# Score maxima of head pairs 1 to 3 computed on both row halves of TensorE from copies with exchanged heads, and one more score tile per unit biased by GpSimd in units 2 to 5

## The edit

Two things and a new order of all four engines' lists. First, for pairs 1 to 3 the SyncE queue copies, from SBUF to SBUF, the high parts of the queries (1024 points) and of the second half of the keys (512 points) of each head into the partitions of the other head (`swapped`, in room of `xo` and of pair 0's `qk`). Of the two matmuls of a tile `m`, the one for keys 0 to 511 stays in the head's own partitions, and the one for keys 512 to 1023 runs in the other 64 partitions from the copy. Pair 0 stays as it was. Second, in units 2 to 5 tiles `s` 1, 3 and 5 of eight are biased by GpSimd, where it was tiles 1 and 4. The first `pv` of unit 0 now waits for only that tile of the values that it reads. In the new lists the projections of pair 1 (keys) and pair 2 stand ahead of `s0.0`.

```diff
 PE_ORDER = order("""
-    qkh0.0 qkh1.0 qkh0.1 qk0.0 qk1.0 qk0.1 m0.0 m0.1 m0.2 m0.3 v0 m0.4 m0.5 m0.6 m0.7 v1 ct0 m1.0 m1.1 v2 s0.0 s0.1
-    s0.2 s0.3 m1.2 qkh1.1 m1.3 qk1.1 v3 m1.4 s0.4 m1.5 pv0.0 m1.6 m1.7 pv0.2 s0.5 pv0.1 ct1 s0.6 m2.0 qkh0.2 m2.1
-    qk0.2 s0.7 pv0.3 pv0.5 s1.0 m2.2 pv0.4 s1.1 s1.2 m2.3 m2.4 pv0.6 s1.3 qkh1.2 m2.5 qk1.2 pv0.7 s1.4 pv1.0 m2.6
-    m2.7 s1.5 pv1.2 m3.0 pv1.1 s1.6 ct2 pv1.3 s1.7 m3.1 qkh0.3 m3.2 qk0.3 pv1.5 s2.0 pv1.4 m3.3 s2.1 s2.2 pv1.6 m3.4
-    rb0 m3.5 s2.3 qkh1.3 m3.6 qk1.3 pv1.7 pv2.0 m3.7 s2.4 m4.0 pv2.2 ct3 m4.1 m4.2 s2.5 pv2.1 s2.6 pv2.3 s2.7 m4.3
...
+    qkh0.0 qkh1.0 qkh0.1 qk0.0 qk1.0 qk0.1 m0.0 m0.1 m0.2 m0.3 m0.4 m0.5 m0.6 v0 m0.7 v1 m1.0 qkh1.1 m1.1 qk1.1
+    qkh0.2 qk0.2 ct0 qkh1.2 qk1.2 m1.2 v2 s0.0 s0.1 s0.2 s0.3 m1.3 m1.4 pv0.0 v3 m1.5 s0.4 m1.6 pv0.2 m1.7 s0.5
+    pv0.1 s0.6 ct1 m2.0 pv0.3 m2.1 s0.7 m2.2 pv0.5 pv0.4 m2.3 pv0.6 m2.4 s1.0 s1.1 s1.2 pv0.7 m2.5 s1.3 s1.4 m2.6
+    pv1.0 m2.7 m3.0 pv1.2 pv1.1 ct2 m3.1 s1.5 s1.6 s1.7 pv1.3 m3.2 qkh0.3 m3.3 qk0.3 pv1.5 s2.0 pv1.4 m3.4 s2.1
+    pv1.6 m3.5 m3.6 s2.2 pv1.7 s2.3 qkh1.3 m3.7 qk1.3 s2.4 pv2.0 pv2.2 ct3 m4.0 pv2.1 s2.5 m4.1 pv2.4 m4.2 s2.6 s2.7
...
 POOL_ORDER = order("""
-    s0.1 s0.4 s1.1 s1.4 s2.1 s2.4 s3.1 parts0 s3.4 fold0.0 fold0.1 fold0.2 s4.1 s4.4 parts1 s5.1 parts2 pads s5.4
-    fold1.0 fold1.1 fold1.2 s6.1 parts3 s6.4 parts4 split s7.1 parts5 parts6 s7.4 parts7 rest1.0.0 rest1.1.0""")
+    s0.1 s0.4 s1.1 s1.4 s2.1 s2.3 s2.5 s3.1 parts0 s3.3 s3.5 fold0.0 fold0.1 fold0.2 s4.1 s4.3 parts1 s4.5 pads s5.1
+    parts2 s5.3 s5.5 fold1.0 fold1.1 fold1.2 s6.1 s6.4 parts3 parts4 s7.1 split parts5 parts6 s7.4 parts7 rest1.0.0
+    rest1.1.0""")
...
+    swapped = [None, *(xo[:, p, :].bitcast(F16)[:, 0:3 * HALF] for p in (2, 3)),
+               qk[:, 0, :, :].rearrange("p s n -> p (s n)")[:, 0:3 * HALF]]
...
+    swap_in = [sem(f"swap_in{p}") for p in range(PAIRS)]
...
+        def swap_heads(p):
+
+            sp.wait_ge(S["qh_ready"], 2 * (p + 1))
+            for hh in range(2):
+                to, a = seat(1 - hh), seat(hh)
+                sp.dma_start(swapped[p][to, 0:N], qk[a, p, QH, :]).then_inc(swap_in[p], 16)
+                sp.dma_start(swapped[p][to, N:], qk[a, p, KH, half(1)]).then_inc(swap_in[p], 16)
+
+        swap_heads(1)
+        swap_heads(2)
         next_bias(2)
+        swap_heads(3)
         load_weights(0)
         next_bias(3)
...
             buf, done = taken(pe, ("m", u, n))
             at = N - (f * HT2 + i + 1) * P
+            if n == 0 and p > 0:
+                pe.wait_ge(swap_in[p], 64)
             for e in range(2):
-                last = nc.tensor.matmul(buf[:, half(e)], qk[seat(hh), p, QH, at:at + P], qk[seat(hh), p, KH, half(e)],
-                                        start=True, stop=True)
+                if e == 0 or p == 0:
+                    queries, keys = qk[seat(hh), p, QH, at:at + P], qk[seat(hh), p, KH, half(e)]
+                else:
+                    queries, keys = swapped[p][seat(1 - hh), at:at + P], swapped[p][seat(1 - hh), N:]
+                last = nc.tensor.matmul(buf[:, half(e)], queries, keys, start=True, stop=True)
             last.then_inc(done, 1)
...
-                    read(pe, ("v", NT // 2 - 1))
                 if u >= 2:
                     pe.wait_ge(S["osb_ready"], u - 1)
+            if u == 0:
+                read(pe, ("v", j // 2))
```

More of the change, by code:

```diff
@@ L90 @@
[L90 to L98, removed]
-DVE_ORDER = order("""
[L101 to L111, removed]
@@ L113 @@
-ACT_ORDER = order("""
[L114 to L124, removed]
@@ new lines @@
+    pv2.3 rb0 s3.0 pv2.6 m4.3 s3.1 s3.2 pv2.5 pv2.7 m4.4 s3.3 s3.4 pv3.0 m4.5 m4.6 s3.5 pv3.2 m4.7 pv3.1 s3.6 ct4
+    s3.7 pv3.4 m5.0 m5.1 pv3.3 m5.2 pv3.6 rb1 s4.0 m5.3 pv3.5 s4.1 s4.2 m5.4 pv3.7 m5.5 s4.3 s4.4 pv4.0 s4.5 m5.6
+    pv4.2 m5.7 gsum0 s4.6 pv4.1 ct5 s4.7 rb2 m6.0 pv4.4 m6.1 m6.2 pv4.3 m6.3 pv4.6 s5.0 m6.4 m6.5 pv4.5 s5.1 s5.2
+    pv4.7 m6.6 s5.3 m6.7 pv5.0 lot0 m7.0 s5.4 s5.5 m7.1 pv5.2 m7.2 rb3 pv5.1 ct6 lot1 m7.3 s5.6 lot2 pv5.4 s5.7 lot3
+    m7.4 pv5.3 m7.5 lot4 pv5.6 s6.0 s6.1 m7.6 pv5.5 lot5 s6.2 m7.7 pv5.7 s6.3 s6.4 ct7 pv6.0 s6.5 pv6.2 gsum1 s6.6
@@ new lines @@
+    pv6.1 s6.7 pv6.3 rb4 s7.0 pv6.5 pv6.4 s7.1 pv6.6 s7.2 rb5 pv6.7 s7.3 s7.4 s7.5 pv7.0 lot6 pv7.2 pa0.0 rb6 pa1.0
+    pa2.0 pb0.0 pb1.0 pb2.0 lot7 s7.6 pv7.1 s7.7 mean1.0 lot8 pv7.3 pv7.5 lot9 pv7.4 lot10 pv7.6 pv7.7 var1.0 pa0.1
+    lot11 ot7 rstd1.0 rb7 pa1.1 pa2.1 pb0.1 pb1.1 pb2.1 fa0.0 fa1.0 mean1.1 fa2.0 fa3.0 fa4.0 fa5.0 var1.1 fa6.0
+    fa7.0 rstd1.1 fa8.0 fa9.0 fa10.0 fa11.0 fa0.1 fa1.1 fa2.1 fa3.1 fa4.1 fa5.1 fa6.1 fa7.1 fa8.1 fa9.1 fa10.1
+    fa11.1""")
+DVE_ORDER = order("""
+    qk0.0 qk1.0 m0.0 qk0.1 m0.1 m0.2 m0.3 m0.4 m0.5 m0.6 m0.7 v0 v1 m1.0 m1.1 qk1.1 qk0.2 m1.2 qk1.2 v2 s0.0 s0.2
+    s0.3 m1.3 m1.4 v3 m1.5 m1.6 m1.7 s0.5 s0.6 m2.0 m2.1 m2.2 s0.7 m2.3 m2.4 s1.0 s1.2 m2.5 s1.3 m2.6 m2.7 m3.0 m3.1
+    s1.5 s1.6 s1.7 m3.2 m3.3 qk0.3 s2.0 m3.4 m3.5 m3.6 s2.2 ot0 m3.7 qk1.3 s2.4 m4.0 m4.1 m4.2 s2.6 s2.7 rb0 s3.0
+    m4.3 s3.2 ot1 m4.4 s3.4 m4.5 m4.6 m4.7 s3.6 s3.7 m5.0 m5.1 m5.2 rb1 s4.0 m5.3 ot2 s4.2 m5.4 m5.5 s4.4 rsum0 m5.6
+    gsum0 m5.7 s4.6 s4.7 rb2 m6.0 m6.1 m6.2 m6.3 s5.0 m6.4 m6.5 s5.2 m6.6 m6.7 ot3 m7.0 s5.4 m7.1 m7.2 rb3 m7.3 s5.6
+    s5.7 m7.4 m7.5 ot4 s6.0 m7.6 s6.2 m7.7 s6.3 rsum1 s6.5 gsum1 s6.6 rb4 ot5 s6.7 s7.0 split s7.2 rb5 s7.3 s7.5 ot6
+    pa0.0 rb6 pa1.0 pa2.0 pb0.0 pb1.0 pb2.0 xs1.0 s7.6 s7.7 centre1.0.0 centre1.0.1 centre1.0.2 sq1.0 pa0.1 rstd1.0
+    ot7 norm1.0.0 norm1.0.1 norm1.0.2 rb7 rest1.0.1 pa1.1 rest1.0.2 pa2.1 pb0.1 pb1.1 pb2.1 xs1.1 centre1.1.0
+    centre1.1.1 centre1.1.2 fa0.0 sq1.1 fa1.0 rstd1.1 fa2.0 norm1.1.0 norm1.1.1 norm1.1.2 rest1.1.1 rest1.1.2 fa3.0
+    fa4.0 fa5.0 fa6.0 fa7.0 fa8.0 fa9.0 fa10.0 fa11.0 fa0.1 fa1.1 fa2.1 fa3.1 fa4.1 fa5.1 fa6.1 fa7.1 fa8.1 fa9.1
+    fa10.1 fa11.1""")
@@ new lines @@
+ACT_ORDER = order("""
+    qk0.0 qk1.0 qk0.1 lift qk1.1 ct0 qk0.2 qk1.2 s0.1 e0.0 e0.1 e0.2 e0.3 s0.4 ct1 e0.5 e0.6 e0.4 e0.7 s1.1 e1.0
+    e1.2 s1.4 e1.1 e1.3 ct2 e1.5 e1.4 sums0 e1.6 qk0.3 e1.7 s2.1 e2.0 s2.3 sums1 e2.2 qk1.3 e2.1 ct3 e2.4 s2.5 e2.3
+    e2.6 e2.5 e2.7 e3.0 s3.1 parts0 e3.2 s3.3 e3.1 sums2 s3.5 e3.4 ct4 e3.3 e3.6 e3.7 e3.5 parts1 s4.1 e4.0 s4.3
+    sums3 e4.2 e4.4 s4.5 e4.1 sign0.0 sign0.1 sign0.2 sign0.3 ct5 e4.3 sign0.4 e4.6 sign0.5 sign0.6 e4.5 sign0.7
+    sign0.8 sign0.9 sign0.10 sign0.11 e4.7 s5.1 e5.0 s5.3 parts2 lot0 e5.2 s5.5 e5.1 sums4 e5.4 ct6 lot1 e5.3 lot2
+    e5.6 lot3 e5.7 lot4 e5.5 parts3 s6.1 lot5 e6.0 sums5 e6.2 s6.4 ct7 e6.3 e6.1 e6.5 sign1.0 e6.4 sign1.1 sign1.2
+    sign1.3 sign1.4 e6.6 sign1.5 parts4 sign1.6 e6.7 sign1.7 s7.1 sign1.8 sums6 e7.0 split e7.2 s7.4 parts5 e7.1
+    lot6 e7.5 parts6 e7.4 lot7 e7.3 e7.6 e7.7 square1.0.0 square1.0.1 square1.0.2 lot8 lot9 sums7 lot10 var1.0 lot11
+    high1.0.0 high1.0.1 parts7 high1.0.2 fa0.0 fa1.0 square1.1.0 square1.1.1 square1.1.2 fa2.0 fa3.0 fa4.0 fa5.0
+    var1.1 fa6.0 fa7.0 high1.1.0 high1.1.1 fa8.0 high1.1.2 fa9.0 fa10.0 fa11.0 fa0.1 fa1.1 fa2.1 fa3.1 fa4.1 fa5.1
+    fa6.1 fa7.1 fa8.1 fa9.1 fa10.1 fa11.1""")
```

## The program it belongs to

```python
def _L0_conv_ref(x, qkv_w, qkv_b, proj_w, proj_b, mlp_w1, mlp_b1, mlp_w2, mlp_b2):
    B, C, H, W = (8, 384, 32, 32); NUM_HEADS = 8; HEAD_DIM = C // NUM_HEADS
    tokens = x.reshape(b, c, n).transpose(0, 2, 1)             # n = 1024
    qkv = (tokens @ qkv_w + qkv_b).reshape(b, n, 3, NUM_HEADS, HEAD_DIM)
    q, k, v = jnp.transpose(qkv, (2, 0, 3, 1, 4))
    attn = jnp.einsum('bhnd,bhmd->bhnm', q * scale, k)
    attn = attn + _relative_bias(h, w, mlp_w1, mlp_b1, mlp_w2, mlp_b2)[None]
    attn = jax.nn.softmax(attn, axis=-1)
    out = jnp.einsum('bhnm,bhmd->bhnd', attn, v)
    out = out.transpose(0, 2, 1, 3).reshape(b, n, c) @ proj_w + proj_b
    return out.transpose(0, 2, 1).reshape(b, c, h, w)

# the layer: x = x + attention(ln_c(x)); t = tokens(x); t = t + ffn(ln_t(t))
```

## Where the time went without the edit

| | before |
|---|---|
| median of 3 runs | 360.99 us (360.23 to 384.14) |
| the profiled execution | 360.44 us, span 358.6 us on the slowest core |
| PE, DVE busy | 313.8 us (88%), 274.4 us (77%) |
| ACT, POOL busy | 195.4 us (54%), 105.1 us (29%) |
| `m` matmuls (L667) | 128, mean 380 ns, union 35.2 us |
| `s` matmuls (L685) | 384, mean 382 ns, union 53.1 us |
| granted clock, mean of the slowest core | 0.96 |

### Profiler output for the unedited kernel

How to read it: one execution, slowest core, us unless ns; L and a number is a source line. 1 busy time by engine, 2 the same in 40 slices (tenths; PEclk the granted TensorE clock), 3 DMA queues, 4 the chain that set the end, 5 groups by cost and what they waited for, 6 DMA issues and landing times.

```text
span 358.6 us, 4560 instructions; the slowest of 8 cores (355.6 to 358.6 us)
## 1 busy us (share of the span) xinstructions
PE 313.8 (88%) x1720; PEld 126.0 (35%) x1720; DVE 274.4 (77%) x405; ACT 195.4 (54%) x254; POOL 105.1 (29%) x96
## 2 busy tenths in 40 slices
PE   0559968999999998999899999789999999999960
PEld 0117323442332331232232333134355554544450
DVE  6987777769668676887899889744818776599956
ACT  3646330164454374566688777886562565597030
POOL 6805520022022022088902888164002010000001
PEclk9995998999999999899999999999989999999995
DMA  5919999100000793804973700000000000000004
GB/s 152 242 17 226 238 211 195 7 0 1 2 0 1 163 206 70 260 6 94 206 138 92 240 3 0 1 2 2 0 0 2 0 2 0 1 3 0 0 2 175
DMA packets 11942, 26.51 MB, mean 74 GB/s; under 512 B 6864, under 2 KB 8912, under 8 KB 10896
## 3 DMA queue, kind: packets, MB, share of 16 engines
q1 hardware_dynamic: 9472, 23.96, 28.3%
q10 hardware_dynamic: 2448, 2.26, 2.8%
HBM read 24.47 MB, written 1.70 MB: 73 GB/s over the span
## 4 chain that ended last, share of the span: by engine, by line
PE 61%; DMA 14%; DVE 11%; ACT 7%; issue 4%; SPq 2%; ACTq 1%; DVEq 0%
DMA bias<-tab 12%; PE acc L701 10%; PE ring L796 9%; PE ring L768 9%; PE ring L685 7%; PE ring L635 6%; PE ring L748 5%; PE ring L667 4%; PE ring L655 4%; PE acc L592 2%; DMA bias<-L_conv_mlp_b 2%; DVE ring L1072 2%; ACT xn L923 2%; ACT zp L885 2%; DVE zp L1079 2%
## 5 line engine op out<-in xcount | busy, mean ns | idle before, releaser
L1072 DVE CUSTOM_DVE_ANT_1 ring<-ring,bias 128x1024 f32<-128x1024 f32 x64 | 77.6, 1238 | 11.5 <-PE ring L667 8.6
L885 ACT ACTIVATE zp<-zp 128x1024 f32<-128x1024 f32 x64 | 66.0, 1048 | 24.2 <-DVE zp L1079 11.2
L701 PE MATMUL acc<-zp,v 128*64 128x512 f32 x256 | 69.3, 623 | 2.2 <-ACT zp L885 2.2
L569 POOL TENSOR_TENSOR zp<-zp,bias 128x1024 f32<-128x1024 f32 x16 | 37.8, 2365 | 108.0 <-ACT zp L878 108.0
L1079 DVE TENSOR_TENSOR zp<-ring,bias 128x1024 f32<-128x1024 f32 x48 | 57.7, 1218 | 10.8 <-PE ring L685 9.7
L685 PE MATMUL ring<-qk 64*128 64x512 f16 x384 | 53.1, 382 | 0.5 <-DVE zp L1079 0.2
L667 PE MATMUL ring<-qk 64*128 64x512 f16 x128 | 35.2, 380 | 7.1 <-DVE cm L1072 2.5
L635 PE MATMUL ring<-xn,room 128*128 128x512 f16 x144 | 34.2, 386 | 0.7 <-DVE xn L373 0.7
L768 PE MATMUL ring<-xn,room 128*128 128x512 f16 x144 | 31.7, 379 | 0.0
L685 PEld LDWEIGHTS ring<-qk 64*128 64x128 f16 x384 | 16.7, 94 | 38.0 <-issue 13.4
L878 ACT ACTIVATE zp<-ring 128x1024 f32<-128x1024 f32 x16 | 16.4, 1022 | 18.7 <-PE ring L685 17.0
(11 more groups left out here) (149 smaller groups left out, 423.0 us busy)
## 6 DMA issues: line engine op xcount, KB each, us to landing
bias<-tab SPq DMA_DIRECT2D x14, 952.0 KB, 18.4
room<-L_ffn_W SPq DMA_DIRECT2D x2, 2304.0 KB, 11.0
bias<-tab ACTq DMA_DIRECT2D x2, 952.0 KB, 16.1
room<-L_conv_qkv_w SPq DMA_DIRECT2D x1, 1728.0 KB, 12.5
t<-x SPq DMA_DIRECT2D x3, 512.0 KB, 6.7
out<-t SPq DMA_DIRECT2D x5, 256.0 KB, 2.2
qk<-L_conv_proj_w SPq DMA_DIRECT2D x2, 288.0 KB, 4.8
qk<-ct ACTq DMA_DIRECT2D x16, 1.0 KB
```

The lines of the kernel that those rows point to most:

```text
L569: nc.gpsimd.tensor_tensor(scores, scores, score_bias(u, j), ALU.add).then_inc(S["pool_added"], 1)
L701: last = nc.tensor.matmul(acc[SEAT * hh:SEAT * (hh + 1), f, :], v[:, j, 2 * p + hh, :], zp[:, (u * NT + j) % Z, hh, :], start=first, stop= ...
L885: nc.scalar.activation(probs(u, j), probs(u, j), ACT.Exp, scale=SCALE).then_inc(S["p_ready"], 1)
L1072: nc.vector.tensor_tensor_reduce(out=image(buf[:, :]), in0=image(buf[:, :]), in1=max_bias(u, hh, i), scale=1.0, scalar=-3.0e38, op0=ALU.ad ...
```

## Forecast, written ahead of the run

TensorE was taken to carry most of the attention chain, VectorE close behind, with bias reloads limiting the gain: 361.0 - 8.5 + 2.5 + 0.5 = 355.5 us, set to 355.0 for deferred products, range 350.5 to 360.0.

## Measured

Run time went up by 2.2%.

The changed kernel takes 369.09 us (median of 4 runs, 366.82 to 370.31), against 361.0 us for the kernel before. The ratio is 1.0218, with a 95% interval of 1.0188 to 1.0247: slower, though the interval leaves open whether by over 2%, and outside the predicted range of 350.5 to 360.0 us. The slowest core of the profiled execution has a span of 368.3 us, against 358.6 us.

A forecast was written before the change was run, and what follows sets the result against it.

The forecast's parts named there:

- A maximum tile spread over both halves: Attention maximum tiles: about 0.33 us instead of 0.54; 10 us for 48 tiles, less 1.5 already overlapped, saves 8.5 us of TensorE.
- Four tiles of 1.218 us leave VectorE: Biased score tiles: VectorE loses 4.9 us, GpSimd gains 9.5 us, ScalarE four copies; no time gained by itself.
- The bias reloads take 2.5 us: Reloads started by units 1 and 3: 42 us not shortened by faster TensorE, about a quarter of the stretch, costing 2.5 us.
- waits behind VectorE another 0.5: Attention units: new waits behind VectorE were expected to take another 0.5 us of the gain.
- The new lists are worth about half a microsecond: Engine lists: deferred products can go into the reload, moving the likeliest time from 355.5 to 355.0 us.
- The strongest way to a slower time: Units 2 to 5: ScalarE-GpSimd path delays products and reload, 2.5 us each, about 363 us; no separate chance given.

## Review

### Why the prediction was wrong

**The main cause.** The new order of ScalarE's list let a 2 KB transfer, the softmax sums of unit 0, be issued at 119.8 us instead of 109.7, 0.12 us behind the first issue of a reload of the bias table, four times 952 KB. It landed after 16.55 us. VectorE's next entry was the reciprocal of these sums, for which it idled 5.40 us; ScalarE, which had to hold the next transfer of sums until then, computed nothing for 8.08 us, and TensorE idled for 4.56 us, and the clock fell to 0.50, 1.2 GHz, from 142 to 150 us. With this one entry (the copy of unit 0's products and the transfer of their sums) moved ahead of the reload, and everything else of the change kept, the kernel took 362.24 us against 369.09: 6.9 of the 8.1 us. In the kernel before, the opposite move of the same entry alone cost 13.7 us (374.69 us); 8.03 us of VectorE's wait there were the transfer, and about 5 ScalarE's own lateness. That the cause is the place in the lists, and not the copies, is shown by the new lists without copies: 370.91 us, with the same transfer taking 17.47 us.

The transfer is issued by ScalarE's queue and the reload by SyncE's. The Trainium skill, DMA: Bandwidth & Descriptors, section "Issuing engines are not separate DMA queues", says that transfers started by different engines end up on the same 16 DMA engines and interleave. By that rule a queue of its own gives the small transfer no engines of its own, and the traces agree. The transfers of unit 0's sums are 288 small packets on ScalarE's queue, q10. In the kernel before they went through by themselves (queue, packets, MB, share of the 16 engines; 109 to 113 us):

```profile
q10 hardware_dynamic: 288, 0.00, 3.3%
```

In the changed kernel not one of them moved from 119.8 to 125 us, 138 went from 125 to 126 us, and the last 150 took until the reciprocal, beside 184 packets of the reload on SyncE's queue, q1 (126 to 137 us):

```profile
q1 hardware_dynamic: 184, 2.32, 102.0%
q10 hardware_dynamic: 150, 0.00, 1.5%
```

The 16 engines were full, and the small packets passed at a rate of less than one for each large one. Why none moved in the first 5 us, the traces don't show. The kernel before could have warned of this. Over it the seven units' transfers of sums took:

```profile
DMA to landing us min/median/max: 2.0/2.1/11.8
```

The 11.8 us belong to a pair issued at 175.59 us, inside its second reload. Their reader, the reciprocal at 191.18 us, came late enough not to wait.

**Step by step.**

1. *A maximum tile spread over both halves carries about 0.33 us where it carried 0.54, 8.5 us of TensorE in all.* Right. The chain has 0.32 us for a tile, and with the copies on the lists of the kernel before TensorE's busy time fell from 313.8 to 304.4 us. No matmul waited for a copy.
2. *Four tiles of 1.218 us leave VectorE, four of 2.365 us reach GpSimd, and no time comes of it by itself.* Right. VectorE's time on such tiles fell from 57.7 to 52.9 us, GpSimd's rose from 37.8 to 47.2, and with four tiles given back to VectorE, in the kernel whose sums go ahead of the reload, the time was 362.88 us for 362.24.
3. *The bias reloads take 2.5 us, about a quarter of the saving, waits behind VectorE another 0.5, and 5.5 us remain.* The mechanism was right and the term mis-sized. Of 9.4 us less TensorE time the copies on the lists of the kernel before brought 1.9 us (359.11 against 361.06). From 120 to 200 us TensorE became idle for 4.66 us more, in the reloads and behind GpSimd's folds of the weights, which follow one biased tile at 155 to 171 us in the chain. VectorE was at 18.5 of 20 us from 180 to 200 us in that kernel, so little could be had there either. The prediction scaled the loss by the length of the reloads, but a saving on TensorE is lost wherever anything else sets the end of the stretch: the reload, the folds or VectorE.
4. *The new lists are worth about half a microsecond, since they may put deferred products into the reload.* This step failed, and it decided the outcome. The new lists, with the third tile on GpSimd and without any copy, cost 9.9 us (370.91 against 361.06). The prediction asked only which products would move into the reload, and neither which other transfer moved across its start nor which in-order list would stand behind that transfer. The one entry that did was worth 6.9 us, and the sign of the whole result hangs on it.
5. *The strongest way to a slower time was GpSimd's three-stage path, 2.5 us in each of four units, for about 363 us.* That the time came out slower is luck for this rival and no support: with the sums ahead of the reload, taking the third tile back changed nothing measurable, and the first reload started 2.65 us later (119.65 against 117.00 us) before any tile of units 2 to 5. Its sum is off as well, since 10 us on top of 355.5 make 365.5 us.

**What stays open.** With the sums ahead of the reload the kernel still takes 362.24 us, 3.1 us more than the copies on the lists of the kernel before. The traces put this at the end of the attention part. The copies of unit 6's products start at 237.25 and 236.24 us, only 1.0 us apart, but from 240 to 260 us TensorE is busy for 17.77 us in the first kernel and without a gap in the second (window, length, busy us of TensorE, its weight loads, VectorE, ScalarE and GpSimd, granted clock, DMA share, GB/s; the first kernel, then the second):

```profile
240.00:260.00 20.00, 17.77 (x98) 7.29 (x100) 9.59 (x13) 10.95 (x13) 7.69 (x4) 0.91 0.01 1
```

```profile
240.00:260.00 20.00, 20.00 (x129) 7.51 (x127) 12.30 (x18) 12.84 (x17) 4.63 (x3) 1.00 0.00 1
```

In the first, ScalarE splits the projection's weights behind the copy of unit 6's products, and the output projection starts at 244.8 us; in the second the split comes ahead of that copy, at 232.6 us, and the projection starts at 237.4 us. The chain of the first:

```profile
240.08 1.47 ACT room L936
...
244.83 3.67 PE ring L770 x9
```

That moving this split forward would bring the 3.1 us back is argued from the trace and not tried. Nor is it settled why unit 0 ended 10 us later in the changed kernel; putting the projections of pair 2 back among the maxima of unit 2, in lists made for their early place, made it later still (377.07 us).

### What to carry to other kernels

Before a list of in-order work is changed, write down every long transfer with its start and end, and check for each small transfer with a waiting reader on which side of it the new list issues it; here one entry was worth 6.9 us, more than three times what the new matmul layout brought. Look in the trace of the kernel before for such a transfer's longest time and not its median: here the 11.8 us stood there. When an engine is relieved, look for the stretches in which another engine or a transfer ends last, and count the saving only outside them: 9.4 us off TensorE were worth 1.9. And when a change brings new lists as well, measure the new layout once on the old lists, and the new lists once without the layout: it separates the two at once.

### What the runs showed of the hardware

- Two matmuls of 64 rows in different partition halves, with outputs in different banks of one PSUM tile, carry 0.32 us together, against 0.54 us in the same half. In pairs 1 and 2 one of them has its operands in `xo` and the other in `qk`, and both have a span of 0.39 us in the changed kernel at full clock. The Trainium skill, TensorEngine Tiling (Array Packing), section "Restrictions and Gotchas", says that different row tiles write to different PSUM banks; this kernel does so, and no run here shows what happens when they don't.
- Copying three pairs' heads from SBUF to SBUF cost nothing that was seen: the copies of 128 KB landed in a median of 2.3 us, those of 64 KB in 2.0 us, and the kernel with them on the lists of the kernel before was faster. Where pair 3's copies fell into the first reload, in that kernel, they landed in 5.1 and 4.9 us.
- A transfer of 2 KB landed in a median of 2.1 us over the kernel before, and in 16.55, 17.47 and 16.82 us when it was issued 0.12 or 0.13 us after the first issue of the bias reload (three kernels); in 8.03 us when it was issued at 132.6 us, deep in the reload; and in up to 11.8 us when issued 10 us into the second reload of the kernel before. The four inside the first reload landed between 137 and 145 us, and none of them got through quickly.
- While the reload filled the 16 engines, the packets of the small transfer passed at less than one for each packet of the reload (150 beside 184 from 126 to 137 us of the changed kernel), after 5 us in which none passed.
